# Linear attention with a chunk state, and a causal mask added by VectorE

**Trace summary.** The page is one execution under the profiler, slowest core; times in us unless marked ns, Lnnn a source line. Parts: engine busy times, 40 slices in busy tenths (PEclk is TensorE's granted clock), DMA queues, the critical chain, the costliest instruction groups (busy, mean ns, idle before and its releaser), DMA issues. The chain is left out here.

```text
span 4114.9 us, 51894 instructions
## 1 busy us (share of the span) xinstructions
PE 3815.0 (93%) x19048; PEld 2746.2 (67%) x19048; DVE 2393.4 (58%) x3950; ACT 1449.7 (35%) x2205; POOL 1332.2 (32%) x1674
## 2 busy tenths in 40 slices
PE   6877999999999999999999999999999999978678
PEld 5755777677767776677767776677767776664423
DVE  5644556555654666556654666456654665465347
ACT  4422342424243433424242433334242433314124
POOL 2421452235312541235313541244213541121114
PEclk9989999999999999999999999999999999987789
DMA  6456533254424433254324533354324433332304
GB/s 234 171 186 245 189 133 139 83 196 158 144 68 179 164 133 127 86 215 147 129 88 154 181 116 135 105 202 138 123 98 180 164 126 105 113 105 73 133 12 153
DMA packets 173802, 579.03 MB, mean 141 GB/s; under 512 B 14728, under 2 KB 14984, under 8 KB 168175
## 3 DMA queue, kind: packets, MB, share of 16 engines
q1 hardware_dynamic: 169854, 568.37, 38.8%
q10 hardware_dynamic: 3696, 7.34, 0.5%
HBM read 490.19 MB, written 84.93 MB: 140 GB/s over the span
## 5 line engine op out<-in xcount | busy, mean ns | idle before, releaser
L1776 PE MATMUL ps_P<-XnT_hi,w_ring 128*128 128x512 f32 x3328 | 1079.6, 406 | 51.6 <-DVE silu L1445 25.7
L1776 PEld LDWEIGHTS ps_P<-XnT_hi,w_ring 128*128 128x128 f32 x3328 | 610.0, 191 | 215.2 <-issue 76.2
L1776 PE MATMUL ps_P<-XnT_lo,w_ring 128*128 128x512 f32 x1664 | 659.0, 396 | 0.0
L1435 DVE TENSOR_REDUCE row_max<-ps_T 128x2 fp32r<-128x768 f32 (+3 forms) x448 | 399.3, 915 | 248.8 <-PE ps_T L1932 238.7
L833 POOL TENSOR_TENSOR pT_lo<-pf,pT_hi 128x512 fp32r<-128x512 f32 x320 | 410.8, 1291 | 303.7 <-ACT pT_hi L971 299.2
L1085 ACT ACTIVATE probs<-ps_E 128x1024 f32<-128x1024 f32 x320 | 327.1, 1022 | 393.2 <-PE ps_E L1947 393.2
L909 POOL TENSOR_TENSOR hT_lo<-hf,hT_hi 128x512 fp32r<-128x512 f32 x128 | 164.3, 1284 | 921.1 <-ACT hT_hi L971 921.1
L851 POOL TENSOR_SCALAR_AFFINE_SELECT probs<-probs 128x512 f32<-128x512 f32 x256 | 159.5, 635 | 652.1 <-ACT probs L1085 651.1
L1776 PEld LDWEIGHTS ps_P<-XnT_lo,w_ring 128*128 128x128 f32 x1664 | 317.6, 191 | 71.4
L1776 PE MATMUL ps_Y<-w_big,hT_hi 128*128 128x512 f32 x896 | 331.5, 416 | 23.0 <-POOL hT_lo L909 11.0
L824 POOL TENSOR_TENSOR sines<-swapped,sinT 128x512 f32<-128x512 f32 x160 | 213.2, 1332 | 348.7 <-ACT swapped L971 342.8
(11 more groups left out here) (307 smaller groups left out, 7263.5 us busy)
## 6 DMA issues: line engine op xcount, KB each, us to landing
w_ring<-split_dram SPq DMA_DIRECT2D x412, 512.0 KB, 3.4
w_big<-split_dram SPq DMA_DIRECT2D x64, 2048.0 KB, 7.8
dec<-decay SPq DMA_DIRECT2D x32, 1024.0 KB, 4.9
split_dram<-w_ring SPq DMA_DIRECT2D x58, 512.0 KB, 4.3
split_dram<-w_big SPq DMA_DIRECT2D x36, 512.0 KB, 4.4
wo1w<-split_dram SPq DMA_DIRECT2D x8, 2048.0 KB, 7.5
gatew<-split_dram SPq DMA_DIRECT2D x7, 2048.0 KB, 10.9
x_dram<-X SPq DMA_DIRECT2D x8, 1024.0 KB, 5.4
```

Of the source, the lines that this page charges most:

```text
L1435: last = dve.reduce_max(row_max[:, g % 2, block, heads_of(ns)].rearrange("p (b n) -> p b n", n=len(ns)), psT[:, :, at:at + len(ns) * w].re ...
L1776: last = pe.matmul(dst, stat[s_], mov[m_], start=first_ and k == 0, stop=last_ and k == n - 1)
```

**Old kernel.**

| what | before |
|---|---|
| median of 3 runs | 4117.93 us |
| profiled execution, its own time / span | 4116.67 us / 4114.9 us |
| TensorE (PE) busy, share of the span, matmuls | 3815.0 us, 93%, 19048 |
| VectorE (DVE) busy | 2393.4 us, 58% |
| ScalarE (ACT) busy | 1449.7 us, 35% |
| GpSimd (POOL) busy | 1332.2 us, 32% |
| granted TensorE clock, mean | 0.967 |

**Task.**

```python
def _lightning_attn(q, k, v):                  # first attention
    def step(kv, inp):
        qi, ki, vi = inp
        scores = einsum('bhid,bhjd->bhij', qi, ki) * diag[None]
        o_intra = einsum('bhij,bhje->bhie', scores, vi)
        o_inter = einsum('bhid,bhde->bhie', qi * q_dec[None, :, :, None], kv)
        kv = blk[None, :, None, None] * kv + einsum('bhjd,bhje->bhde', ki * k_dec[None, :, :, None], vi)
        return (kv, o_intra + o_inter)
...
scores = einsum('bhtd,bhsd->bhts', q, k) / sqrt(HD)    # second attention
mask = triu(full((T, T), -inf), k=1)
attn = softmax(scores + mask[None, None, :, :], axis=-1)
y = einsum('bhts,bhsd->bhtd', attn, v)
```

**Patch.** In the first attention the 512 positions are taken as two chunks of 256. Inside a chunk three jobs (of 512 columns) stand for the two diagonal blocks and the one below them. From the first chunk a state, the sum over 256 positions of key times decayed value, is formed for the four heads (two jobs), and the second chunk reads it with two jobs of two heads each. The keys are transposed back by four matmuls to serve as the stationary side. The raw-weight buffers, the gate's buffer and the places of some norms and copies move with it.

In the second attention the two mask matmuls of a step go; VectorE adds the mask to the corner blocks in the bank, and then takes the maxima. Two copies of VectorE (`QT` of the second pair, `yT`) go to ScalarE.

```diff
 def blocks(n, g):                                   # TensorE
     pe.wait_ge(*rope_lo.need(n, g, NU - 1))
-    for k in range(NBLK + LAG):
-        if k < NBLK:
-            i, j = BLOCKS[k]
-            dst = fill(TB[k % 2], p_f.need(n, g, k))
-            product(dst..., [(halves(kT, cols(j)), halves(qT, slice(None), cols(i)))])
-        if g and k in WO_AT:
-            output(n, g - 1, WO_AT[k])
-        m = k - LAG
-        if m >= 0:
-            ...
-            product(dst[:, :], [(halves(v, j, cols(g)), halves(pT, m % 4, slice(None)))], j == 0, j == i)
+    for k in range(2, 6):
+        score_product(n, g, k)
+    state(n, g)
+    if g == 0:
+        all_values(n, 3)
+    else:
+        output(n, g - 1, 2)
+        output(n, g - 1, 3)
+    value_product(n, g, 2)
+    value_product(n, g, 3)
+    score_product(n, g, 6)
+    score_product(n, g, 7)
+    value_product(n, g, 4)
+    for k in INTER:
+        state_product(n, g, k)
+    for k in range(5, 8):
+        value_product(n, g, k)
...
+def keys_back(n, g):
+    pe.wait_ge(*rope_lo.need(n, g, 0))
+    dst = fill(keys_bank(g), rope_hi.need(n, g, KEYS_AT))
+    for t in range(2):
+        for s_ in range(2):
+            last = pe.matmul(dst[:, cols(2 * t + s_)], kT[s_][:, cols(t)], identr[:, :], start=True, stop=True)
...
 def blocks(n, g):                                   # VectorE
+    for k in range(2):
+        if g == 0:
+            values_low(n, k)
+        scaled_values(n, g, k)
+    if g:
+        accumulate(n, g - 1, 0)
+        accumulate(n, g - 1, 1)
     dve.wait_ge(*dec_in.need(n, g))
-    for k in range(NBLK + LAG + 1):
...
+    for k in range(2, 6):
+        scaled_scores(n, g, k)
+    dve.wait_ge(*p_hi.need(n, g, P_HI["state"]))
+    low(kv[1][:, :], ps[PB[g % 2]][:, :], kv[0][:, :]).then_inc(*p_f.hit(n, g, P_F["state"]))
...
 def scores(c, i):                                   # TensorE, second attention
...
-    for q in range(2):
-        corner = dst[q].rearrange("p (n s) -> p n s", n=nh)[:, :, (4 // nh - nc_) * P:512 // nh]
-        last = pe.matmul(corner..., ident_b[:, :], mask[:, :].unsqueeze(1).to_broadcast([P, max(nh, nc_), P]), ...)
...
 if quad1(i):                                        # VectorE, second attention
     dve.wait_ge(*score1.need(c, g, x_))
+    dve.tensor_tensor(corner..., corner..., mask[:, :]...to_broadcast([P, 2, max(nh, len(STEPS1[x_])), P]), ALU.add)\
+        .then_inc(*corner_done.hit(c, g, x_))
+    dve.wait_ge(*corner_done.need(c, g, x_))
     for block, ns, at in STEPS1[x_]:
         last = dve.reduce_max(...)
...
-def queries_in(c, g, bank):                         # VectorE
-    dve.wait_ge(*pack.need(c, g, 1))
-    dve.tensor_copy(QT[:, g % 3, 1, :], ps[bank][:, :]).then_inc(*QT1_done.hit(c, g))
...
+def queries_in(c, g, banks):                        # ScalarE
+    for pair, done in enumerate((QT0_done, QT1_done)):
+        act.wait_ge(*pack.need(c, g, pair))
+        copy(QT[:, g % 3, pair, :], ps[banks[pair]][:, :]).then_inc(*done.hit(c, g))
```

More of the change, by code:

```diff
@@ L32, with score_job, heads_of_part @@
 ZERO_POINT = 128.0
[L33 to L36, removed]
+NJOB, NRING, SCORES, INTER = 10, 8, range(2, 8), (8, 9)
+def score_job(k):
+    return divmod(k - SCORES[0], 3)
+def heads_of_part(part):
+    return slice(0, HG) if part == 2 else slice(2 * part, 2 * part + 2)
+P_F = {k: n for n, k in enumerate((0, 1, 2, 3, 4, 5, "state", 6, 7, 8, 9, "sum0", "sum1"))}
+P_HI = {k: n for n, k in enumerate((0, 1, 2, 3, "state", 4, 5, 6, 7, 8, 9))}
+UNIT_AT, KEYS_AT = (0, 1, 2, 3, 5), 4
 HEADS1 = [(q, n) for q in range(2) for n in range(2)]
@@ L175 @@
 assert len(PIECES) == NUNITS == len(set(PIECES))
+MOVED = sum(len(at) for key, at in FIRST.items() if key[0] != "slot")
 INDEX = {p: r for r, p in enumerate(PIECES)}
@@ L306, in build @@
         v = [sb(f"v_{n}", [P, NT, KV0 * P], F32R, A) for n in ("hi", "lo")]
-        raw_b = sb("raw_b", [P, 2, 512], c=A)
+        kv = [sb(f"kv_{n}", [P, HG * P], F32R, A) for n in ("hi", "lo")]
         pad("pad_a", 0.5, A)
@@ L328, in build @@
         B.close()
+        Z = ExitStack()
+        pad("pad_z", 50, Z)
+        gate_buf = sb("gate_buf", [P, NT, D], c=Z)
+        Z.close()
         C = ExitStack()
@@ L694, in _ @@
                         big(n, BIG_O + g)
-                        for k in range(NBLK + LAG + 1):
+                        for k in range(4):
                             if n == 0:
@@ L825, in rope @@
                         .then_inc(*sine_done.hit(n, g, u))
+                    if g == 2 and u and n:
+                        rstds("pc", n - 1, u - 1)
             def blocks(n, g):
[L828 to L830 removed]
+                for k in range(NJOB):
+                    lin = (n * KV0 + g) * NRING + k
+                    if k < NRING and lin >= 4:
                         pool.wait_ge(pv.sem, lin - 3)
[L832 to L834 removed]
+                    pool.wait_ge(*p_hi.need(n, g, P_HI[k]))
+                    if k < NRING:
+                        pool.tensor_tensor(pT[1][:, k % 4, :], pf[:, k % 2, :], pT[0][:, k % 4, :].bitcast(F32),
+                                           ALU.subtract).then_inc(*p_lo.hit(n, g, k))
+                    else:
+                        h = slice(2 * (k - NRING), 2 * (k - NRING) + 2)
+                        pool.tensor_tensor(oT[1][:, h, 2 * P:4 * P], pf[:, k % 2, :].rearrange("p (h i) -> p h i", h=2),
+                                           oT[0][:, h, 2 * P:4 * P].bitcast(F32), ALU.subtract).then_inc(*p_lo.hit(n, g, k))
             def clear_pads(c):
@@ L1011, in rope_high @@
                 act.wait_ge(*rope_sum.need(n, g, u))
-                copy(kT[0][:, :] if u == 0 else qT[0][:, u - 1, :], roped[:, u % 3, :]).then_inc(*rope_hi.hit(n, g, u))
+                copy(kT[0][:, :] if u == 0 else qT[0][:, u - 1, :], roped[:, u % 3, :])\
+                    .then_inc(*rope_hi.hit(n, g, UNIT_AT[u]))
             def rope(n, g):
@@ L1024, in rope @@
                         first(("p", g, u))
+                act.wait_ge(*proj.need(n, g, KEYS_AT))
+                copy(kv[0][:, :], ps[keys_bank(g)][:, :]).then_inc(*rope_hi.hit(n, g, KEYS_AT))
                 rope_high(n, g, NU - 1)
@@ new lines, in values_high @@
+            def values_high(n, t):
+                act.wait_ge(*vals.need(n, t))
+                if t < 2:
+                    if t == 0 and n >= 2:
+                        act.wait_ge(*x3_out.need(n - 2))
+                    copy(v32[:, t, :], ps[YB[t % 2]][:, :])
+                copy(v[0][:, t, :], ps[YB[t % 2]][:, :]).then_inc(*v_hi.hit(n, t))
+            def blocks(n, g):
+                for k in range(NJOB):
+                    if k == 4:
+                        act.wait_ge(*pv.need(n, g, 1))
+                        copy(kv[0][:, :], ps[PB[g % 2]][:, :]).then_inc(*p_hi.hit(n, g, P_HI["state"]))
+                    if k == 6 and g == 0:
+                        values_high(n, 2)
+                        values_high(n, 3)
+                    if k == 6 and n == 0:
+                        first(("blk", g, 0))
+                        first(("blk", g, 1))
+                    if k == 7:
+                        if g:
+                            act.wait_ge(*wo.need(n, g - 1, 1))
+                        elif n >= 2:
+                            act.wait_ge(*gate_out.need(n - 2))
+                        act.wait_ge(*pv.need(n, g, 4))
+                        for h in range(2):
+                            copy(oT[0][:, 2 * h:2 * h + 2, 0:2 * P], ps[EB[h]][:, :].rearrange("p (h i) -> p h i", h=2))\
+                                .then_inc(*o_hi.hit(n, g, h))
+                    lin = (n * KV0 + g) * NRING + k
+                    if k < NRING:
@@ L1040, in blocks @@
                         if lin >= 4:
                             act.wait_ge(pv.sem, lin - 3)
[L1042 to L1045, removed]
+                        act.wait_ge(*p_f.need(n, g, P_F[k]))
+                        copy(pT[0][:, k % 4, :], pf[:, k % 2, :]).then_inc(*p_hi.hit(n, g, P_HI[k]))
+                    else:
+                        h = k - NRING
@@ L1046, in blocks @@
                         if g:
[L1047 to L1052, removed]
+                            act.wait_ge(*wo.need(n, g - 1, 3))
+                        act.wait_ge(*p_f.need(n, g, P_F[f"sum{h}"]))
@@ L1054, in layout_high @@
+                        copy(oT[0][:, 2 * h:2 * h + 2, 2 * P:4 * P], pf[:, k % 2, :].rearrange("p (h i) -> p h i", h=2))\
+                            .then_inc(*p_hi.hit(n, g, P_HI[k]))
+                    if n == 0 and k in (6, 7):
+                        first(("blk", g, k - 4))
             def layout_high(c, g):
@@ L1090, in step @@
                 if pack_q_at(i) is not None:
-                    queries_in(c, pack_q_at(i), spare(at, c == NB - 1)[0])
+                    queries_in(c, pack_q_at(i), spare(at, c == NB - 1))
+                if values_at(i) and values_at(i)[1]:
+                    g = values_at(i)[0]
```

(142 more changed lines are left out.)

132 lines of the change are left out of this document (52 added, 80 removed).

**Estimate beforehand.** The prediction took TensorE to bound the kernel, busy nine tenths of the time in both attentions. 4118 less 60 (first attention) less 10 (second attention) gave about 4048 us, between 3985 and 4105.

**Outcome.** Change in run time: -1.2%.

The changed kernel takes 4071.89 us (median of 4 runs, 4069.46 to 4074.42) against 4119.0 us before: a ratio of 0.9883, 95% interval 0.9867 to 0.9898, 47 us less. It is inside the forecast range, and 24 us above its point.

The account below looks back on a forecast made before the run.

Parts of the forecast that it names:

- the 60 us forecast for the first attention: First attention: 70 us from fewer and shorter matmuls, less 10 us for values behind norms, net 60 us.
- the 10 us forecast for it: Second attention: about 40 us from mask matmuls removed, less about 30 us of TensorE stops, net 10 us.
- The matmuls that the state saves: First attention: a group falls from 13.8 us to about 11.6, so 32 groups give 70 us.
- Waits of the same size, in other places: First attention: TensorE's 48.2 us of waits for GpSimd's low halves were expected to stay that size but move elsewhere.
- The values behind the norms: First group of each batch in the first attention: values behind the norms may cost 10 us.
- The mask: Second attention: 320 mask matmul pairs at 0.15 us or less give about 40 us; VectorE's adds bring about 30 us of stops.
- The rival path, slower by stops: Mask chain stops TensorE 0.4 us at 320 steps (130 us), new attention's waits double (64 us): about 4200 us; slower 0.07.

Follow-up runs that it names:

- the last experiment: Against the kernel with outputs between the scores: VectorE takes four norm statistics earlier in each batch's second group, not ahead of the next scores; 3991.75 us.

**Why the prediction was right in its sign and range, and where its sum failed.**

**What decided the outcome.** The change saved TensorE work in both attentions and gave most of the first attention's saving back: with four scores in a row on two banks TensorE stopped for 1.5 to 1.9 us in every group (one key head of one batch), and most of these stops were followed by a stretch of 3.4 us at half the clock, 1.2 instead of 2.4 GHz. Putting the output products between the scores, with the same work, brought 4071.9 us down to 4023.4 us, and moving four norm statistics of VectorE out of the one stop left brought 3991.8 us: 80 us that the two kinds of stop, with the clock behind them, had cost. What the change did gain, 47 us, came mostly from elsewhere: with the mask on VectorE alone the kernel gained 24.0 us; with the state alone it gained 17.5 us, nearly all of it in batch 0, whose first attention fell from 232.8 to 216.4 us. These two make 41.5 us; the rest, 5 to 6 us, no run places.

**Luck in the sum.** Of the 60 us forecast for the first attention about 25 came, 17.5 us in batch 0 and 8 us in the other seven batches, where some 50 had been expected. The second attention gave more than the 10 us forecast for it. That the time lies only 24 us from the point is in part because these two errors have opposite signs.

**The matmuls that the state saves: right.** The forecast was 2.2 us a group. From the first attention of batches 1 to 7 (rounds 1 to 7 of the pipeline, 28 groups) take the time in which TensorE stood, and half of the time at the lower clock; what is left is the work:

| kernel | length | TensorE stood | at half clock | work left | saved a group |
|---|---|---|---|---|---|
| before | 1445.2 us | 48.7 | 3.4 | 1394.8 | |
| changed | 1437.5 us | 68.5 | 81.9 | 1328.1 | 2.4 |
| outputs between the scores | 1385.0 us | 43.8 | 27.3 | 1327.5 | 2.4 |
| and norm statistics earlier | 1358.0 us | 23.6 | 6.8 | 1331.0 | 2.3 |

The work is nearly the same in the three new kernels, and the saving of the forecast is there.

**"Waits of the same size, in other places": the step that failed.** The waits' sum was of that order (48.7 us became 68.5 us in these rounds). But a sum was the wrong thing to forecast. Before, they came in pieces of at most 0.7 us in a round such as round 4, and the clock stayed at 2.4 GHz. Now they came mostly as stops of 1.5 to 1.9 us, and 81.9 us were spent at 1.2 GHz against 3.4 us: about 39 us more lost, by half of the time at that clock, beside 20 us of longer waits. Together they take 59 of the 67 us of work saved. The prediction had what it needed to see the first stop: two banks, two scaled values and two accumulations ahead of the scores on VectorE, and the pace of GpSimd; it had no term for the clock. The Trainium skill, page "TensorE: Matmul & The Clock Gate", section "HAM oscillation — how this bites in real kernels", prices time at the lower clock in the same way, as that time times (1 - 1.2/2.4); the table agrees, as the work left agrees within 3.5 us across kernels with 81.9, 27.3 and 6.8 us at that clock. By that price a stretch of 3.4 us costs 1.7 us; groups of the changed kernel with the stop and without the stretch, against the same group of other rounds with both, measure 1.0 to 1.7 us (39.6 and 39.8 us against 40.8 to 41.2; 51.7 against 53.3 and 53.4).

**The values behind the norms: not a cost that showed.** The prediction set 10 us aside for the values product that stands behind the norms in the first group of each batch. That group fell in the changed kernel, from about 55.5 to 53.3 us in most rounds, and the waits of the values for their low halves fell from 4.1 to 2.0 us in the whole trace.

**The mask: right in sign, both sizes wrong.** 40 us saved less 30 us of stops were forecast; alone it measured 24 us. The saving was priced by one pair of mask matmuls, 0.15 us from its first start to the next instruction, a matmul of 128 rows. That was a cheap pair. Behind 144 of the 192 pairs of 256 columns a matmul of 64 rows stood, as in this piece of the trace before, 0.33 us from start to start:

```profile
1608.02 0.39 PE L1932 MATMUL ps_T<-mask,ident_b 128*128 128x256 bf16 x2
1608.35 0.50 PE L1947 MATMUL ps_E<-QT,KT 64*128 64x384 f32 x4
```

Over all 320 pairs the same distance, without waits, has a median of 0.32 us for the 192 pairs of 256 columns and of 0.22 us for the others, 79.5 us in all. The stops were of the kind foreseen (scores waiting for the maxima at the wide steps), and waits for the maxima rose from 18.9 to 71.8 us with the mask alone, 53 us where 30 were put. They are not all: in the whole trace TensorE stood 300.0 us before and 373.9 us with the mask alone, 74 us more, 10 of them in the second scores, which wait for ScalarE's `probs`. By the reckoning of the table above the work fell by 94 us, more than the distances of the pairs add up to. 94 less 74, and less 2 for the clock, is the 18.5 us between the two traces (24 us between the medians). These stops cost little through the clock: the slots of rounds 1 to 6 of the changed kernel, in which the second attention runs, have 3.4 us at half clock each, against 3.4 us in three of them before.

**The rival path, slower by stops:** both of its parts were there in a smaller size, 53 us of waits for the maxima instead of 130 in the mask chain, and about 59 us instead of 64 for the waits and the clock in the first attention of batches 1 to 7, most of it through the clock, which the rival did not name; but the work saved was larger.

**Open:** batch 0's 17.5 us were not taken apart by a run; by sum only, TensorE stood 36.7 us there instead of 45.3, which leaves about 9 us for less work and the clock. Why five of the 28 stops had no stretch at half clock behind them stays open too. So does what the two copies moved to ScalarE matter apart from the mask, and where the 15 us of work lie that went with the mask beyond the distances of its pairs.

**What to carry to other kernels.**

When matmuls go out of a dense stretch, check what filled the waits between them: here the stop ahead of the third score went when an output product stood behind the second score and another behind the third. Forecast stops by their single length, not only by their sum: here most stops of 1.5 to 1.9 us cost another 1 to 1.7 us through the clock, while in the kernel before waits of at most 0.7 us, about two thirds of the sum, cost only themselves. And price an instruction by the median over its occurrences, together with the instruction behind it, not by one line of a timeline.

**What the runs showed of the hardware that was not expected.**

A single stop of 1.5 to 2.9 us between dense matmuls was in most cases followed by 3.4 us at 1.2 GHz: behind 23 of the 28 stops of the changed kernel, 81.9 us in 28 groups. In rounds 3 to 7 of the kernel before, with waits of at most 0.7 us, the first attention had no time at 1.2 GHz. That the stop brings it, and not the new matmuls, shows in the last experiment: a change of VectorE's order alone took the stop of 2.89 us away, and the stretch at half the clock behind it went as well. The matmuls right behind the stop could still run at the full rate (256 columns every 0.12 us behind the stop of 2.89 us), and the granted clock fell only 1.5 us after that stop had ended, and 0.5 us after the stop of 1.90 us shown above, so a matmul that shows a long duration is not always next to the wait that brought it.
